# The experts' tiles fetch their rows and add their results to the output, in place of dispatch and combine passes

### What is the reference?

```python
xn = rms_norm(layernorm(x), norm_scale)
scores_topk, idx = jax.lax.top_k(xn @ w_router.T, 2)
weights = jax.nn.softmax(scores_topk, axis=-1)
# each token goes to 2 of 8 experts
u, gate = split(moe_linear(xn, idx, w_up))
down = moe_linear(u * silu(gate), idx, w_down)
out = sum(down * weights, over the 2 choices) + layernorm(x)
x = x + out
```

### What does the change do?

The output becomes S + 128 rows in HBM, in token order. As soon as the residual is there, SyncE stores it to the output, and the normalised rows to `x_rows` in HBM. The routing now builds a table that tells for each of the 39 x 128 slots which token it holds and with which weight: VectorE makes one-hot tensors of the slot and of the tile of every pair, and 32 accumulating matmuls sum them in PSUM. For each tile GpSimd gathers the 128 rows from `x_rows` with one indirect DMA; an empty slot fetches row 0. ScalarE multiplies the result by the slot's weight as it copies it out of PSUM. GpSimd then adds the tile's rows to the output with one indirect DMA that adds at its destination; empty slots add to the 128 spare rows behind the output. Each add waits until the add before has landed. GpSimd's program is in the order gather j, add j-3, gather j+1, add j-2.

```diff
-            def load_slots(j, b):
-                sp.dma_start(xs_nat[b], xs_dram[ds(j * P, P), :]).then_inc(sem(f"slots_loaded_{b}"), 16)
-
-            sp.wait_ge(sem("dispatched"), 16 * 2 * T)
-            sp.wait_ge(sem("tokens_turned"), 4 * T // 2 + 2)
-            sp.wait_ge(sem("routed"), 1)
-            for j in range(2):
-                load_slots(j, j)
-            with sp.Fori(1, NT // 2) as i:
-                for b in range(2):
-                    sp.wait_ge(sem("slots_turned"), 2 * i + b - 1)
-                    load_slots(2 * i + b, b)
-            sp.wait_ge(sem("slots_turned"), NT - 2)
-            load_slots(NT - 1, (NT - 1) % 2)
-            for g in range(QB):
-                sp.wait_ge(sem("summed"), TB * (g + 1))
-                sp.dma_start(out[:, TB * g:TB * g + TB, :], x_res[:, TB * g:TB * g + TB, :]).then_inc(sem("out_stored"), 16)
-            sp.wait_ge(sem("out_stored"), 16 * QB)
+            def rows(t):
+                return t.rearrange("(t p) d -> p t d", p=P)
+
+            sp.wait_ge(sem("rows_made"), 1)
+            sp.dma_start(rows(out[0:S]), x_res[:, :, :]).then_inc(sem("out_stored"), 16)
+            sp.dma_start(out[S:S + P], x_res[:, 0, :]).then_inc(sem("out_stored"), 16)
+            sp.wait_ge(sem("rows_made"), 2)
+            sp.dma_start(rows(x_dram), xr).then_inc(sem("rows_stored"), 16)
+            sp.wait_ge(sem("out_stored"), 32)
+            sp.wait_ge(sem("y_added"), 16 * NT)
...
-            done(nc.gpsimd.memset(zeros, 0.0), "counts_made")
-            pool.dma_start(xs_dram.rearrange("(j p) d -> p j d", p=P), zeros.unsqueeze(1).to_broadcast([P, NT, D])).then_inc(sem("slots_cleared"), 16)
             pool.wait_ge(sem("tile_added1"), T + 1)
             done(nc.gpsimd.iota(tile_no, pattern=[[1, NT]], base=0, channel_multiplier=0), "counts_made")
 
 
-            pool.wait_ge(sem("slots_cleared"), 16)
-            pool.wait_ge(sem("placed"), 1)
-            for t in range(T):
-                for k in range(2):
-                    nc.gpsimd.indirect_dma_start(xs_dram[:, :], bass.IndirectOffsetOnAxis(place[:, k * T + t:k * T + t + 1], 0),
-                                                 xr[:, t, :], None).then_inc(sem("dispatched"), 16)
-
-            def store_y(j, b):
+            def gather(j):
+                if j >= 2:
+                    pool.wait_ge(sem("slots_turned"), j - 1)
+                nc.gpsimd.indirect_dma_start(xs_nat[j % 2], None, x_dram[:, :], bass.IndirectOffsetOnAxis(from_row[:, j:j + 1], 0)).then_inc(sem(f"slots_loaded_{j % 2}"), 16)
+
+            def add_rows(j):
                 pool.wait_ge(sem("y_copied"), j + 1)
-                pool.dma_start(ys_dram[ds(j * P, P), :], y_nat[b]).then_inc(sem(f"y_stored_{b}"), 16)
-
-            with pool.Fori(0, NT // 2) as i:
-                for b in range(2):
-                    store_y(2 * i + b, b)
-            store_y(NT - 1, (NT - 1) % 2)
-            for b in range(2):
-                pool.wait_ge(sem(f"y_stored_{b}"), 16 * ((NT + 1 - b) // 2))
-            for t in range(T):
-                for k in range(2):
-                    nc.gpsimd.indirect_dma_start(y_of[:, t, k, :], None, ys_dram[:, :],
-                                                 bass.IndirectOffsetOnAxis(place[:, k * T + t:k * T + t + 1], 0)).then_inc(sem(f"gathered_{t // TB}"), 16)
+                if j:
+                    pool.wait_ge(sem("y_added"), 16 * j)
+                nc.gpsimd.indirect_dma_start(out[:, :], bass.IndirectOffsetOnAxis(to_row[:, j:j + 1], 0), y_nat[j % 2], None,
+                                             compute_op=ALU.add).then_inc(sem("y_added"), 16)
+
+            pool.wait_ge(sem("slots_known"), 1)
+            pool.wait_ge(sem("rows_stored"), 16)
+            gather(0)
+            gather(1)
+            pool.wait_ge(sem("out_stored"), 32)
+            for j in range(2, NT + 3):
+                if j < NT:
+                    gather(j)
+                if j >= 3:
+                    add_rows(j - 3)
...
+                for q in range(4):
+                    pe.wait_ge(sem("slot_hot"), q + 1)
+                    for m in range(T // 2 * q, T // 2 * (q + 1)):
+                        last = mm(ps[:, 7, 0:2 * NT], slot_hot[:, m, :], tile_value[:, m, :, :].rearrange("p i n -> p (i n)"), start=m == 0, stop=m == 2 * T - 1)
+                last.then_inc(sem("slots_summed"), 1)
                 pe.wait_ge(sem("experts_loaded"), 32)
                 pe.wait_ge(sem("placed"), 1)
+                pe.wait_ge(sem("slots_known"), 1)
...
                 def copy_y(j, b):
                     act.wait_ge(sem("down_done"), j + 1)
                     if not isinstance(j, int) or j >= 2:
-                        act.wait_ge(sem(f"y_stored_{b}"), 16 * (j // 2) if isinstance(j, int) else 8 * (j - b))
-                    nc.scalar.copy(y_nat[b], ps[:, 6 + b, 0:D]).then_inc(sem("y_copied"), 1)
+                        act.wait_ge(sem("y_added"), 16 * (j - 1))
+                    weight = slot_weight[:, j:j + 1] if isinstance(j, int) else slot_weight[:, ds(j, 1)]
+                    nc.scalar.activation(y_nat[b], ps[:, 6 + b, 0:D], ACT.Copy, scale=weight).then_inc(sem("y_copied"), 1)
...
-                step(v.tensor_copy(place, place_f.rearrange("p k t -> p (k t)")))
-
-                dve.wait_ge(sem("counts_made"), 5)
+                step(v.tensor_scalar(tile_of, place_f.rearrange("p k t -> p (k t)"), 1.0 / P, -127 / 256, ALU.mult, ALU.add))
+                step(v.tensor_scalar(tile_of, tile_of, MAGIC, MAGIC, ALU.add, ALU.subtract))
+                step(v.scalar_tensor_tensor(slot_of, tile_of, -float(P), place_f.rearrange("p k t -> p (k t)"), ALU.mult, ALU.add))
+                step(v.tensor_tensor(tile_hot, tile_of.unsqueeze(2).to_broadcast([P, 2 * T, NT]), tile_row.unsqueeze(1).to_broadcast([P, 2 * T, NT]), ALU.is_equal))
+                by = lambda t: t.rearrange("p (k t) n -> p k t n", k=2)
+                v.tensor_tensor(by(tile_value[:, :, 0, :]), by(tile_hot), token1.unsqueeze(1).unsqueeze(3).to_broadcast([P, 2, T, NT]), ALU.mult).then_inc(sem("tile_value"), 1)
+                v.tensor_tensor(by(tile_value[:, :, 1, :]), by(tile_hot), top1[:, 4:6, :].unsqueeze(3).to_broadcast([P, 2, T, NT]), ALU.mult).then_inc(sem("tile_value"), 1)
+                dve.wait_ge(sem("tile_value"), 2)
+                for q in range(4):
+                    m = slice(T // 2 * q, T // 2 * (q + 1))
+                    v.tensor_tensor(slot_hot[:, m, :], slot_of[:, m].unsqueeze(2).to_broadcast([P, T // 2, P]), lane.unsqueeze(1).to_broadcast([P, T // 2, P]),
+                                    ALU.is_equal).then_inc(sem("slot_hot"), 1)
+
+                dve.wait_ge(sem("counts_made"), 4)
                 step(v.tensor_copy(tile_f, tile_no))
                 step(v.tensor_tensor(ended[:, :, 0:E - 1], end[0:1, 0:E - 1].unsqueeze(1).to_broadcast([1, NT, E - 1]),
                                      tile_f.unsqueeze(2).to_broadcast([1, NT, E - 1]), ALU.is_le))
                 step(v.tensor_reduce(expert_f, ended[:, :, 0:E - 1], AX.X, ALU.add))
                 v.tensor_copy(expert_of, expert_f).then_inc(sem("placed"), 1)
+
+                dve.wait_ge(sem("slots_summed"), 1)
+                token, weight = ps[:, 7, 0:NT], ps[:, 7, NT:2 * NT]
+                step(v.tensor_copy(slot_weight, weight))
+                step(v.tensor_scalar(slot_f, token, 1.0, 0.0, ALU.subtract, ALU.max))
+                step(v.tensor_copy(from_row, slot_f))
+                step(v.tensor_scalar(slot_pad, token, 0.5, pad_row[:, 0:1], ALU.is_le, ALU.mult))
+                step(v.tensor_tensor(slot_pad, slot_pad, token, ALU.add))
+                step(v.tensor_scalar(slot_pad, slot_pad, 1.0, None, ALU.subtract))
+                v.tensor_copy(to_row, slot_pad).then_inc(sem("slots_known"), 1)
...
-                step(v.tensor_tensor(x_res[:, :, :], x_res[:, :, :], xr, ALU.add))
-                step(v.tensor_tensor(xr, xr, ln_rstd[:, :].unsqueeze(2).to_broadcast([P, T, D]), ALU.mult))
+                v.tensor_tensor(x_res[:, :, :], x_res[:, :, :], xr, ALU.add).then_inc(sem("rows_made"), 1)
+                v.tensor_tensor(xr, xr, ln_rstd[:, :].unsqueeze(2).to_broadcast([P, T, D]), ALU.mult).then_inc(sem("rows_made"), 1)
                 route()
...
-                for g in range(QB):
-                    dve.wait_ge(sem(f"gathered_{g}"), 16 * 2 * TB)
-                    for k in range(2):
-                        for t in range(TB * g, TB * g + TB):
-                            to = x_res[:, t, :]
-                            ins = v.scalar_tensor_tensor(to, y_of[:, t, k, :], top1[:, 4 + k, t:t + 1], to, ALU.mult, ALU.add)
-                            if k:
-                                ins.then_inc(sem("summed"), 1)
-                            elif t % TB < TB - 1:
-                                step.count(ins)
-                            else:
-                                step(ins)
```

(28 more changed lines are left out.)

### What does the profiler show before the change?

One profiled execution on the slowest core, in us unless ns is written; L12 is line 12 of the kernel. 1 busy time (PEld: TensorE's weight loads), 2 busy tenths in 40 slices (PEclk: granted clock), 3 DMA queues, 4 the chain that ended last, 5 costly groups with the idle time before them and its releaser, 6 DMA issues.

```text
span 1617.3 us, 29841 instructions
## 1 busy us (share of the span) xinstructions
PE 1300.0 (80%) x12278; PEld 586.6 (36%) x12279; DVE 638.6 (39%) x886; ACT 1023.4 (63%) x1255; POOL 130.6 (8%) x156
## 2 busy tenths in 40 slices
PE   7859999999994797307759999999993409999960
PEld 4323333333332443206423333333331305666640
DVE  4444553344344535785452233233136502222213
ACT  4549999999992334870259999999992102222210
POOL 1130000000000000000040000000000160000026
PEclk9979999999996898658879999999996559999995
DMA  7572221311211001003072010100005221111114
GB/s 269 214 248 82 86 94 32 103 35 50 62 43 32 0 0 43 0 0 131 8 276 86 2 42 2 42 2 2 2 2 207 122 97 36 45 45 44 44 49 136
DMA packets 46304, 113.85 MB, mean 70 GB/s; under 512 B 4761, under 2 KB 24857, under 8 KB 44986
## 3 DMA queue, kind: packets, MB, share of 16 engines
q1 hardware_dynamic: 39528, 92.48, 16.6%
q0 software_dynamic: 6368, 18.94, 3.6%
q10 hardware_dynamic: 290, 0.70, 0.1%
HBM read 70.68 MB, written 41.74 MB: 70 GB/s over the span
## 4 chain that ended last, share of the span: by engine, by line
PE 75%; DVE 8%; ACT 7%; POOL 4%; issue 3%; DMA 3%; DVEq 0%; POOLq 0%; SPq 0%; ACTq 0%
PE ps L670 23%; PE ps L683 21%; PE ps L823 9%; PE ps L777 5%; PE ps L840 4%; PE ps L790 3%; PE ps L565 2%; ACT streams L1018 2%; POOL xs L514 2%; POOL arena L529 2%; PE ps L697 2%; PE ps L634 1%; PE ps L608 1%; DMA arena<-stack_q 1%; PE ps L832 1%
## 5 line engine op out<-in xcount | busy, mean ns | idle before, releaser
L1018 ACT ACTIVATE streams<-ps 128x1024 f32<-128x1024 f32 x832 | 765.6, 1263 | 9.7 <-PE ps L670 9.1
L670 PE MATMUL ps<-arena 99*32 99x512 bf16 x6656 | 465.7, 383 | 15.5 <-DMA arena<-stack_q 15.3
L683 PE MATMUL ps<-streams,arena 128*32 128x512 f32 x3328 | 430.6, 593 | 1.0 <-ACT streams L1018 1.0
L670 PEld LDWEIGHTS ps<-arena 99*32 99x32 bf16 x6656 | 153.6, 96 | 421.6 <-ACT streams L1018 216.5
L823 PE MATMUL ps<-arena,streams 128*128 x312 | 143.4, 603 | 2.5 <-ACT streams L1073 2.5
L1288 DVE COPY streams<-ps 128x512 f32<-128x512 f32 x32 | 22.1, 692 | 300.4 <-PE ps L683 300.4
L683 PEld LDWEIGHTS ps<-streams,arena 128*32 128x32 f32 x3328 | 101.2, 111 | 87.7 <-ACT streams L1018 2.8
L1529 DVE TENSOR_TENSOR streams<-ps,streams 128x512 f32<-128x512 f32 x39 | 27.0, 692 | 224.9 <-ACT streams L1086 224.9
L1291 DVE RECIPROCAL streams<-streams 128x512 f32<-128x512 f32 x32 | 107.3, 3353 | 1.1
L1086 ACT ACTIVATE streams<-ps 128x512 f32<-128x512 f32 x39 | 23.3, 597 | 123.4 <-PE ps L823 123.4
L777 PE MATMUL ps<-streams 128*128 x192 | 82.7, 593 | 0.4 <-ACTq L1039 0.4
(11 more groups left out here) (211 smaller groups left out, 1190.6 us busy)
## 6 DMA issues: line engine op xcount, KB each, us to landing
arena<-stack_q SPq DMA_DIRECT2D x8, 1584.0 KB
arena<-stack_k SPq DMA_DIRECT2D x8, 1287.0 KB
stage<-in_mask_Bx1xSxS_if SPq DMA_DIRECT2D x16, 400.5 KB, 3.2
stage<-in_mask_Bx1xSxS_if SPq DMA_DIRECT2D x16, 400.0 KB, 3.2
stack_q<-w_ffn SPq DMA_DIRECT2D x8, 768.0 KB, 3.9
xs<-w_ffn POOLq DMA_DIRECT2D x1, 4992.0 KB, 20.0
streams<-xs SPq DMA_DIRECT2D x39, 128.0 KB, 2.0
ys<-w_in POOLq DMA_DIRECT2D x39, 128.0 KB, 2.0
```

The costliest lines, as they stand in the source:

```text
L670: last = mm(ps[32 * c:32 * c + 32, 2 * b + i, :], k_stack[0:STACK + NPART, blk, h, at:at + 32], q_ring[0:STACK + NPART, qb % 2, h, :], sta ...
L683: last = mm(ps[32 * i:32 * i + 32, 6 + g % 2, :], v_aug[:, k, g // 2 * 4 + i, g % 2 * DK:g % 2 * DK + 32], ring[:, (2 * t + i // 2) % RING ...
L1018: nc.scalar.activation(ring[:, n % RING, :], ps[:, 2 * (n % 3):2 * (n % 3) + 2, :].rearrange("p b n -> p (b n)"), ACT.Exp, scale=DK ** -0. ...
```

### How fast was the old version?

| What | Value |
|---|---|
| median of three runs | 1620.75 us |
| the profiled execution's own time | 1618.94 us |
| its span in the trace | 1617.3 us |
| TensorE busy | 1300.0 us, 80% of the span |
| VectorE, ScalarE, GpSimd busy | 638.6, 1023.4, 130.6 us |
| a scatter, from issue to landing (median) | 2.4 us |
| routing's small operations on VectorE, one each | 0.18 to 0.30 us |
| VectorE, 128x4096 float32 multiply (line 1522) | 4.4 us |
| load of the experts' weights, last DMA activity before the scatters | 1270 us |
| rows made (lines 1521, 1522) | between 1260 and 1270 us |
| from one tile's store to the next in the steady loop | 5.82 us |
| granted TensorE clock, 1290 to 1330 us | 0.50 |
| granted TensorE clock, 1370 to 1480 us | 1.00 |

### Faster or slower?

The kernel now needs 5.1% more time.

The changed kernel takes 1704.61 us (median of four runs, 1700.58 to 1708.23) against 1621.65 before: ratio 1.0511, 95% interval 1.0485 to 1.0537. It is slower by 5.1%. The profiled execution took 1700.58 us, its span is 1698.5 us, 81.2 more than before.

The account below looks back on a forecast made before the run. The loop was to pay, TensorE waiting in order for gathered rows: gains of 19 us (front) and 47 (end) lead to 1551, and 35 waits of 2.2 us add 77, giving 1628 us; 8 in 10 between 1592 and 1700.

Parts of the forecast that it names:

- Front: Before the first tile: 45.3 us removed, 26 us added for one-hot tensors, matmuls, small operations and one gather; a gain of 19.
- End: After the last matmul: the last rows need about 5 us instead of 52, a gain of 47.
- The wait: In the loop: TensorE waits for gathered rows issued behind GpSimd's add, 2.2 us in each of 35 tiles, 77 us.
- The stall is too short to let the clock fall, I think.: In the loop: TensorE's wait of 2.2 us a tile leaves its clock up; no time was added for it.
- If the add costs no more than a plain scatter: Strongest way to the faster side, in the loop: the stall stays at 1.6 us a tile, giving 1607 us.
- If the add takes 4 us and more: Slower case, in the loop: a much slower add in GpSimd's same queue gives 1680 us and above.

### Why was the prediction wrong?

The main cause: in GpSimd's program the gather of tile j+1 stands behind the add of tile j-3, whose rows are ready only when TensorE is already working on tile j. So the gathered rows came 2.4 us late in each of 35 tiles (82.8 us), and in 29 of these tiles TensorE's clock went from 2.4 to 1.2 GHz for most of the matmuls right behind the wait (granted 1.00 in one wait of 2.30 us and for 0.5 us of work behind it, then 0.50 for 3.4 us), so that its work in the loop took 58.5 us more. With the gather issued ahead of the add, and nothing else changed, the kernel took 1562.24 us instead of 1704.61: the loop went from 375.4 back to 234.1 us. The forecast was 1628 us against 1620.75 before, with a chance of 0.53 for slower: the direction was right, but not the size, 83 us in place of 7, and most of the gap is the clock, which the forecast had put at nothing.

Point by point:

- **Front, forecast 26 us in place of 45, a gain of 19.** Right; the first tile started 21.3 us earlier. The 32 one-hot matmuls took 14.0 us (forecast 15). The row stores stayed hidden behind the routing, as said.
- **End, forecast 5 us behind the last matmul in place of 52.** The gain was there, but it was 38.7, not 47. The last adds go one after the other, 3.8 us to land each, with the time to see it and to copy the next rows in between, and the program closes after that: 13.7 us.
- **The wait, forecast 2.2 us in 35 tiles, 77 us.** Right in mechanism and nearly in size: 35 waits, 82.8 us. It was made of the add's issue, 1.88 us from its start to that of the gather where I had taken 1.27, and a gather that landed after 2.8 us where I had taken 2.4.
- **"The stall is too short to let the clock fall, I think."** This is the step that failed. The granted clock in the loop was 0.85, not 0.98 as before the change, and TensorE was busy there for 289.8 us in place of 231.3. With two useless matmuls ahead of each wait the clock stayed at 1.00 and the down matmuls took 73.7 us in place of 115.1; the kernel became 45.6 us faster for doing more. The forecast counted an idle time of 2.2 us as 2.2 us; here the price was 82.8 us of waiting and 58.5 us of slow matmuls behind it, seven tenths on top.

Added up from the forecast 1628, which had been worked out from the span before (1617.3) and so is a span: front -2, end +8, waits +6, clock +58 make 1698, the span measured.

- **If the add costs no more than a plain scatter: a stall of 1.6 us, forecast 1607.** With the scatter made plain the stall was 1.76 us and the time 1634.35: still above the kernel before, since the end cost more than forecast and the clock still fell in 5 of the 35 tiles.
- **If the add takes 4 us and more: forecast 1680 and above.** The time did lie above 1680, but not in this way: the add held GpSimd for 1.88 us, and the rest was the clock.

The Trainium skill, page "TensorE: Matmul & The Clock Gate", section "HAM oscillation — how this bites in real kernels", describes this pattern: a kernel that waits for a DMA once per tile lets the clock fall each time, so that every tile starts slow. The page's example waits 3 to 5 us for some 2 us of matmuls. The trace agrees in the pattern, not in the sizes: here waits of mostly 2.1 to 2.4 us in a cycle of 10 us were enough in 29 of 35 tiles, and the down matmuls behind a wait of 2.30 us took 3.43 us instead of 1.89, though the first 0.5 us of work behind it was still at the full clock.

### What carries over to other kernels?

An engine that issues both what the next tile needs and what an old tile leaves behind should issue the first ahead of the second; here the swap was worth 142 us at the price of no buffer, because the buffer that a gather fills had been free for a tile already. Look for it where a load moves from a queue of its own onto one that waits for results: before, SyncE loaded the rows and GpSimd only stored, and neither stood in the other's way.

Price a stall of TensorE in a loop by what runs behind it too. A mean wait of 1.8 us per tile cost 0.4 us more than itself (14.7/35, with the scatter made plain), one of 2.4 us cost 1.7 us more (58.5/35, with the add), so that 0.6 us of longer issue decided over some 65 us.

### What did the runs show of the hardware?

- An indirect DMA of 128 rows of 1 KB that adds at its destination in HBM takes GpSimd 1575 ns to issue, a plain one 987 ns; it lands 3.8 us after its start, the plain one 2.4. What the additional time is spent on isn't shown.
- A gather of such rows lands 2.8 to 2.9 us after its start (medians) behind such an add, and just as late behind a plain scatter (2.8): the add ahead of it did not hold it up.
- The Trainium skill, page "DMA: Bandwidth & Descriptors", section "SWDGE vs HWDGE vs iDMA", says that accumulating during a DMA is for DMAs issued from GpSimd. No run here tried the add from another engine.
- With a mean wait of 2.4 us per cycle of 10 us TensorE's granted clock was 0.85, with 1.76 us per 7.9 us 0.98, and with two matmuls ahead of the wait, which left 0.75 us of it, 1.00. Tile by tile, no wait under 2.06 us had slow down matmuls behind it; waits of 2.06 to 2.52 us had them in most tiles but not in all (2.21 us with the add and 2.52 us with the plain scatter stayed fast). So the length of the wait alone does not decide; what does isn't shown.
- The clock's fall can come behind the wait and not in it: at 1456.9 to 1459.7 us of the changed kernel, some 2.3 us of waiting and 0.5 us of work, it was 1.00, and for the 3.4 us of work after that 0.50.
